# The wavelet stage image by image, in the layout of the tokens

**Profile.** One profiled execution on the slowest core, in us unless ns is written; L12 is line 12 of the kernel. 1 busy time (PEld: TensorE's weight loads), 2 busy tenths in 40 slices (PEclk: granted clock), 3 DMA queues, 4 the chain that ended last, 5 costly groups with the idle time before them and its releaser, 6 DMA issues.

```text
span 154.8 us, 2550 instructions; the slowest of 8 cores (150.8 to 154.8 us)
## 1 busy us (share of the span) xinstructions
PE 112.5 (73%) x852; PEld 78.9 (51%) x852; DVE 113.6 (73%) x298; ACT 66.4 (43%) x142; POOL 50.8 (33%) x67
## 2 busy tenths in 40 slices
PE   0000104929984966789999898999899899899891
PEld 0000103628773833556766466556566366567780
DVE  1489699767299499889767789958995632278893
ACT  3002050001441402185768768657673866832260
POOL 2439929955750605022412600000241026021000
PEclk9999999975899699999999999999999999999999
DMA  4989200600077689753265555115000000000007
GB/s 124 250 265 321 98 0 0 135 0 0 0 205 208 181 181 242 184 166 102 72 173 173 163 148 152 56 49 157 1 4 2 0 4 4 0 0 0 2 4 271
DMA packets 13394, 15.86 MB, mean 102 GB/s; under 512 B 2116, under 2 KB 10436, under 8 KB 13252
## 3 DMA queue, kind: packets, MB, share of 16 engines
q1 hardware_dynamic: 13284, 15.67, 36.2%
q10 hardware_dynamic: 96, 0.02, 0.1%
HBM read 10.34 MB, written 4.19 MB: 94 GB/s over the span
## 4 chain that ended last, share of the span: by engine, by line
PE 52%; DVE 23%; POOL 8%; issue 6%; ACT 5%; DMA 3%; DVEq 0%; ACTq 0%; POOLq 0%
PE ps_o L1042 9%; PE ps_s L1027 8%; DVE negm L810 6%; PE ps_m L1014 5%; PE ps_a L979 4%; PE ps_b L986 4%; DVE prob L658 4%; PE ps_m L1137 3%; DMA img<-x 3%; PE ps_a L972 3%; PE ps_s L1066 3%; PE ps_b L979 2%; PE ps_a L995 2%; DVE res L794 2%; ACT parts L504 2%
## 5 line engine op out<-in xcount | busy, mean ns | idle before, releaser
L810 DVE TENSOR_REDUCE negm<-ps_m 128x2 f32<-128x512 f32 x64 | 41.2, 682 | 12.1 <-PE ps_m L1014 12.1
L575 ACT ACTIVATE prob<-ps_s 128x512 f32<-128x512 f32 x64 | 36.7, 599 | 18.5 <-PE ps_s L1027 18.0
L1014 PE MATMUL ps_m<-ks,qs 96*128 96x256 bf16 x128 | 23.9, 273 | 1.9 <-DVE negm L810 1.8
L1027 PE MATMUL ps_s<-qs,ks 98*128 98x256 bf16 x128 | 24.0, 274 | 1.6 <-ACT prob L575 1.4
L1066 PE MATMUL ps_s<-w_attn,ident 128*128 128x256 f32 x32 | 11.8, 525 | 8.4 <-DVE img L305 8.4
L1042 PE MATMUL ps_o<-prob,vaug 128*32 128x256 f32 x256 | 17.1, 385 | 0.0
L447 POOL TENSOR_TENSOR parts<-res,parts 128x512 bf16<-128x512 f32 x7 | 8.4, 1200 | 24.0 <-ACT parts L504 24.0
L1027 PEld LDWEIGHTS ps_s<-qs,ks 98*128 98x128 bf16 x128 | 10.5, 97 | 10.5 <-ACT prob L575 7.5
L1014 PEld LDWEIGHTS ps_m<-ks,qs 96*128 96x128 bf16 x128 | 11.7, 97 | 6.0 <-DVE negm L810 4.2
L1062 PE MATMUL ps_o<-gpart,blk 128*128 128x10 f32 x4 | 1.0, 315 | 17.8 <-DVE gpart L658 17.8
L1066 PEld LDWEIGHTS ps_s<-w_attn,ident 128*128 128x128 f32 x32 | 8.5, 280 | 10.0 <-issue 8.5
(11 more groups left out here) (148 smaller groups left out, 209.8 us busy)
## 6 DMA issues: line engine op xcount, KB each, us to landing
parts_scratch<-parts SPq DMA_DIRECT2D x8, 256.0 KB, 2.5
qs<-parts_scratch SPq DMA_DIRECT2D x16, 128.0 KB, 2.7
ks<-parts_scratch SPq DMA_DIRECT2D x16, 128.0 KB, 2.7
gw<-gate_w SPq DMA_DIRECT2D x1, 1152.0 KB, 9.7
img<-x SPq DMA_DIRECT2D x2, 512.0 KB, 8.1
h<-img SPq DMA_DIRECT2D x8, 128.0 KB, 2.7
parts_scratch<-parts SPq DMA_DIRECT2D x8, 128.0 KB, 2.3
ks<-parts_scratch SPq DMA_DIRECT2D x16, 64.0 KB, 2.7
```

The costliest lines, as they stand in the source:

```text
L575: act.activation(flat(prob[:, h % 8]), ps_s[h % 2][:], ACT.Exp, scale=SCALE).then_inc(exp_ok, 1)
L810: dve.tensor_reduce(negm[:, i % 2, half, c, 2 * j:2 * j + 2], scores, AX.X, ALU.max, negate=True).then_inc(max_ok, 1)
L1014: last = pe.matmul(ps_m[g % 3][:, j * T:(j + 1) * T], qs[i % 2][0:KS, 2 * pair + j, c * P:(c + 1) * P], ks[i % 2][0:KS, 2 * pair + j], sta ...
L1027: last = pe.matmul(ps_s[h % 2][:, c * T:(c + 1) * T], ks[i % 2][0:KM, h, c * P:(c + 1) * P], qs[i % 2][0:KM, h], start=True, stop=True)
```

**Timings so far.**

| | before |
|---|---|
| time, median of 3 (lowest to highest) | 157.34 us (156.71 to 157.81) |
| time of the profiled execution | 156.63 us |
| its span on the slowest core (all: 150.8 to 154.8) | 154.8 us |
| busy TensorE matmul | 112.5 us, 73% |
| busy VectorE | 113.6 us, 73% |
| busy ScalarE | 66.4 us, 43% |
| busy GpSimd | 50.8 us, 33% |
| HBM traffic | 10.34 MB read, 4.19 MB written |

**Task.**

```python
for _ in range(3):                       # cur = img, 256 x 256
    cur, h, v, d = _dwt2(cur)            # sums and differences of column pairs, then of row pairs
    details.append((h, v, d))
rec = cur * sigmoid(cur.reshape(B, -1) @ Wa + ba)
for (h, v, d), (Wd, bd) in zip(reversed(details), det_params):
    w = softmax(stack([h, v, d], 1).reshape(B, -1) @ Wd + bd)      # three gates per image and level
    rec = _idwt2(rec, h * w0, v * w1, d * w2)
h = rec
h = h + attention(layernorm(h))          # 16 heads of 16, value = key, then Wo and bo
h = h + ternary_linear(layernorm(h))
```

**Modification.** Each image is loaded straight into `h1` with two rows on a partition. The column pairs of all levels and the row pairs of level 1 are taken by VectorE or GpSimd; the row pairs of levels 2 and 3 lie across partitions and are taken by TensorE, as products with matrices of sums and differences (`rows`). VectorE does images 0 and 2, GpSimd images 1 and 3; for the latter ScalarE copies the row sums out of PSUM and adds up the products of the gates. Gates are computed for one image at a time. The inverse writes `h1` in place. The ramp is now one `start()` on each engine and a slot -1 in which the projections of image 2 are placed; those of image 3 lie in slot 0. The maxima of image 1 in slot 0 begin at head 3. Cut to its core:

```diff
-LEVELS = 3
-GI = 2
-NG = NI // GI
-IP = P // GI
...
+HALF = E // 2
+BANDS = [(P, HALF), (P // 2, E // 4), (P // 4, E // 8)]
...
+        def forward_sides(eng, seq, i):
+            x2 = columns(i)
+            eng.tensor_tensor(sd[i][:, 0], x2[:, :, :, 0], x2[:, :, :, 1], ALU.add)
+            seq.link(eng.tensor_tensor(sd[i][:, 1], x2[:, :, :, 0], x2[:, :, :, 1], ALU.subtract))
+        def forward_bands(eng, seq, i):
+            even, odd = sd[i][:, :, 0], sd[i][:, :, 1]
+            eng.tensor_tensor(band[i][:, 0:2], even, odd, ALU.add)
+            seq.link(eng.tensor_tensor(band[i][:, 2:4], even, odd, ALU.subtract))
+            n = HALF // 2
+            a, lo = pairs(band[i][:, 0]), pairs(t2[i][:, 0:n])
+            eng.tensor_tensor(t2[i][:, 0:n], a[:, :, 0], a[:, :, 1], ALU.add)
+            seq.link(eng.tensor_tensor(t2[i][:, n:2 * n], a[:, :, 0], a[:, :, 1], ALU.subtract))
+            eng.tensor_tensor(t2[i][:, 2 * n:2 * n + n // 2], lo[:, :, 0], lo[:, :, 1], ALU.add)
+            eng.tensor_tensor(t2[i][:, 2 * n + n // 2:3 * n], lo[:, :, 0], lo[:, :, 1], ALU.subtract
+                              ).then_inc(t2_ok[i], 1)
+        def inverse(eng, seq, i, u):
+            n = HALF // 2
+            g = gate[:, i]
+            eng.tensor_tensor(x3[i][:], u[:, 3 * n:5 * n].rearrange("p (b j) -> p b j", b=4),
+                              g[:, APPROX:6].unsqueeze(2).to_broadcast([P, 4, n // 2]), ALU.mult)
+            seq.link(eng.tensor_tensor(y2[i][:, 1:4], u[:, 0:3 * n].rearrange("p (b j) -> p b j", b=3),
+                                       g[:, OF_LEVEL[1]].unsqueeze(2).to_broadcast([P, 3, n]), ALU.mult))
+            seq.link(eng.tensor_tensor(x3[i][:, 0:2], x3[i][:, 0:2], x3[i][:, 2:4], ALU.add))
+            a2 = pairs(y2[i][:, 0])
+            eng.tensor_tensor(a2[:, :, 0], x3[i][:, 0], x3[i][:, 1], ALU.add)
+            seq.link(eng.tensor_tensor(a2[:, :, 1], x3[i][:, 0], x3[i][:, 1], ALU.subtract))
+            seq.link(eng.tensor_tensor(y2[i][:, 0:2], y2[i][:, 0:2], y2[i][:, 2:4], ALU.add))
+            a1 = pairs(band[i][:, 0])
+            eng.tensor_tensor(a1[:, :, 0], y2[i][:, 0], y2[i][:, 1], ALU.add)
+            seq.link(eng.tensor_tensor(a1[:, :, 1], y2[i][:, 0], y2[i][:, 1], ALU.subtract))
+            eng.wait_ge(fine_ok, i + 1)
+            eng.tensor_tensor(sd[i][:, :, 0], band[i][:, 0:2], band[i][:, 2:4], ALU.add)
+            seq.link(eng.tensor_tensor(sd[i][:, :, 1], band[i][:, 0:2], band[i][:, 2:4], ALU.subtract))
+            x2 = columns(i)
+            eng.tensor_tensor(x2[:, :, :, 0], sd[i][:, 0], sd[i][:, 1], ALU.add)
+            eng.tensor_tensor(x2[:, :, :, 1], sd[i][:, 0], sd[i][:, 1], ALU.subtract).then_inc(h1_ok[i], 1)
...
-            sp.dma_start(img[0][:], x[0]).then_inc(x_in[0], 16)
-            sp.dma_start(gw[:, GW_SIZE[0]:], gate_w[:, GW_SIZE[0]:]).then_inc(gates_in, 16)
-            sp.dma_start(gw[:, 0:GW_SIZE[0]], gate_w[:, 0:GW_SIZE[0]]).then_inc(gates0_in, 16)
-            sp.dma_start(gbias[:], gate_b).then_inc(gbias_in, 16)
-            sp.dma_start(img[1][:], x[1]).then_inc(x_in[1], 16)
+            def image_in(i):
+                sp.dma_start(h1[:, i].rearrange("p c e -> p (c e)"), x[i]).then_inc(x_in[i], 16)
+            image_in(0)
+            sp.dma_start(gw1[:].rearrange("p k n -> p (k n)"), gate_w1).then_inc(gw1_in, 16)
+            sp.wait_ge(zeroed, 1)
+            sp.dma_start(gw2[0:P:2].rearrange("p k n -> p (k n)"), gate_w2).then_inc(gw23_in, 16)
+            sp.dma_start(gw3[0:P:4], gate_w3).then_inc(gw23_in, 16)
+            sp.dma_start(gbias[:, APPROX:], gate_b).then_inc(gbias_in, 16)
+            image_in(1)
+            image_in(2)
             sp.dma_start(w_attn[:].rearrange("p n c e -> p (n c e)"), attn_w).then_inc(attn_w_in, 16)
+            image_in(3)
             sp.dma_start(w_ffn[:].rearrange("p n c e -> p (n c e)"), ffn_w).then_inc(ffn_w_in, 16)
...
-            def tokens_in(g):
-                sp.wait_ge(rec_ok, g + 1)
-                if g == 0:
-                    sp.wait_ge(rec_pool, 1)
-                for i in range(GI):
-                    for b in range(CB):
-                        first = (i * CB + b) * (IP // CB)
-                        sp.dma_start(h1[:, g * GI + i, :, b * CW:(b + 1) * CW],
-                                     img[g][first:first + IP // CB].rearrange("p (r c e) -> p r c e", c=QC, e=CW)
-                                     ).then_inc(h1_in[g * GI + i], 16)
...
-            pool.wait_ge(x_in[0], 16)
-            forward(pool, seq, 0, 0, POOL_PAIRS).then_inc(fwd0_pool, 1)
-            pool.wait_ge(fwd0_pool, 1)
-            pool.wait_ge(fwd0_dve, 1)
-            pool.wait_ge(gates0_in, 16)
-            size = GW_SIZE[0] // 3
-            pool.tensor_tensor(junk[:, 2 * size:3 * size], coef[0][0][:, 1:4].rearrange("p b r c -> p (b r c)"),
-                               gw[:, 2 * size:3 * size], ALU.mult).then_inc(prod0_pool, 1)
-            pool.wait_ge(x_in[1], 16)
-            forward(pool, seq, 1, 0).then_inc(fwd_done, 1)
-            pool.wait_ge(scaled, LEVELS - 1)
-            pool.wait_ge(back1_ok, 1)
-            back_rows(pool, seq, 0, 0, POOL_PAIRS)
-            back_columns(pool, 0, 0, POOL_PAIRS).then_inc(rec_pool, 1)
-            pool.wait_ge(fwd_done, 1)
-            seq.link(forward(pool, seq, 1, 1))
-            forward(pool, seq, 1, 2).then_inc(fwd_done, 1)
...
+            def fine_product(i, k):
+                pool.tensor_tensor(products[:, k * 3 * HALF:(k + 1) * 3 * HALF],
+                                   band[i][:, 1:4].rearrange("p b j -> p (b j)"), gw1[:, k], ALU.mult
+                                   ).then_inc(prod_ok, 1)
...
+            def start():
+                pool.wait_ge(x_in[1], 16)
+                forward_sides(pool, seq, 1)
+                forward_bands(pool, seq, 1)
+                pool.wait_ge(gw1_in, 16)
+                for k in range(3):
+                    fine_product(1, k)
+                coarse_products(1)
+                pool.wait_ge(x_in[3], 16)
+                forward_sides(pool, seq, 3)
+                rstd(0)
+                pool_inverse(1)
+                forward_bands(pool, seq, 3)
+                rstd(1)
+                low_part(0, 1)
+                pool.wait_ge(gsum_ok[1], 1)
+                for k in range(3):
+                    fine_product(3, k)
+                low_part(1, 0)
+                coarse_products(3)
+                low_part(1, 1)
+                rstd(2)
+                pool_inverse(3)
+                low_part(2, 0)
+                rstd(3)
+                low_part(2, 1)
+                pool.wait_ge(ffn_w_in, 32)
+                add_bias(0)
+                low_part(3, 0)
+                low_part(3, 1)
+                for i in range(1, NI):
+                    add_bias(i)
...
+            def product_sum(i, first, size, scale, n):
+                here = products[:, first:first + size]
+                return act.activation(here, here, ACT.Copy, scale=scale, accum_out=gpart[:, i, n:n + 1])
+            def fine_sum(i, k):
+                act.wait_ge(prod_ok, 5 * (i // 2) + k + 1)
+                product_sum(i, k * 3 * HALF, 3 * HALF, 0.5, OF_LEVEL[0].start + k)
...
             def start():
+                row_maps_ready()
                 dve.wait_ge(x_in[0], 16)
-                forward(dve, seq, 0, 0, DVE_PAIRS).then_inc(fwd0_dve, 1)
-                dve.wait_ge(fwd0_dve, 1)
-                dve.wait_ge(fwd0_pool, 1)
-                for l in range(1, LEVELS):
-                    link(forward(dve, seq, 0, l))
-                dve.wait_ge(gates_in, 16)
-                for n in (9, 6, 7, 8, 3, 4, 5):
-                    gate_product(0, n)
-                dve.wait_ge(gates0_in, 16)
-                for n in (0, 1):
-                    gate_product(0, n, last=(n == 1))
+                forward_sides(dve, seq, 0)
+                forward_bands(dve, seq, 0)
+                fine_products(0)
+                coarse_products(0, ps_s[0])
                 gate_logits(0)
                 gate_values(0)
-                back_top(0)
-                bands_scaled(0, 1)
-                back_rows(dve, seq, 0, 1)
-                back_columns(dve, 0, 1).then_inc(back1_ok, 1)
-                dve.wait_ge(back1_ok, 1)
-                bands_scaled(0, 0)
-                back_rows(dve, seq, 0, 0, DVE_PAIRS)
-                back_columns(dve, 0, 0, DVE_PAIRS).then_inc(rec_ok, 1)
-                dve.wait_ge(fwd_done, 1)
-                dve.wait_ge(gprod, 1)
-                for n in (0, 1, 2):
-                    gate_product(1, n)
+                dve.wait_ge(gate_ok, 1)
+                inverse(dve, seq, 0, ps_s[0])
                 variance1(0)
-                dve.wait_ge(fwd_done, 2)
-                for n in (9, 6, 7, 8, 3, 4, 5):
-                    gate_product(1, n, last=(n == 5))
+                gate_logits(1)
+                dve.wait_ge(x_in[2], 16)
```

(229 more changed lines are left out.)

525 lines of the change are left out of this document (223 added, 302 removed).

**Estimate beforehand.** The prediction took one chain, from an image's first transfer to the first scores, to bound the kernel where the change acts. First scores 3 us earlier plus 2 us of departed projections made 5 us: 152.3 us, range 146 to 159.

**Effect.** Run time went up by 7.7%.

The changed kernel took 168.81 us (median of 4 runs, 168.0 to 170.16) against 157.03 us before (156.48 to 157.81): ratio 1.0767, 95% interval 1.0627 to 1.0906. It is slower by 11.8 us. The profiled execution took 168.0 us, with a span of 166.2 us on its slowest core.

What follows compares the result with a forecast made beforehand.

Steps and rivals of the forecast that it cites:

- Step 1: Start of the kernel: without the relayout transfer, VectorE alone brings image 0's normalised tokens at about 25, 9 us earlier than 33.33.
- Step 2: At the first row maxima, 8 of the 9 us are left; VectorE gets there near 46, before 53.99.
- Step 3: Among the maxima: GpSimd delays image 2's normalisation, VectorE idles 4 us, shared slowing costs 1; first scores at about 63, before 66.30.
- Step 4: From the first scores on: TensorE is full (22.92 of 24 us), and image 2's projections leaving the stage save another 2 us.
- The other side: GpSimd's share of images 1 and 3 runs long, holding images 2 and 3 back 8 us more: about 160 us; slower 0.16.

**Why the prediction was wrong.**

**The main cause.** The change made the kernel 11.8 us slower, 168.8 us against 157.0, mainly through the new order of slots -1 and 0, and next through the wavelet work of image 3 that it put behind the first row maxima. With only the order of those two slots put back and the new wavelet stage kept, the kernel took 159.7 us instead of 168.8, and in the profiled executions, 8.0 us apart, slots 0 and 1 were 8.3 us shorter. With the wavelet work of image 3 left out as well, and 10 unread matmul records added that alone were worth 0.6 us, it took 154.5 us. The wavelet stage itself, up to the first row maxima, won 4.4 us: they began at 49.64 against 53.99. These 4.4 us would make 152.6 us of the 157.0; the 1.9 us left over to 154.5 have no run of their own. Slot -1 has 1.5 us more in that trace (14.3, before 12.8), and the first maxima themselves began at 47.7 to 50.5 in runs that changed nothing ahead of them.

**Step 1: the relayout transfer goes, and image 0 is ready about 9 us earlier, at about 25.** Right in mechanism, with a slip in the sum: from 33.33 to 25 are 8.3 us, not 9. The normalised tokens came at 26.37, 7 us earlier.

**Step 2: 8 of these are left at the first maxima, at 46.** Mis-sized by 3.6 us: 4.4 us were left. With the inverse of image 2 and its gates ahead of the maxima, VectorE reached them at 49.64.

**Step 3: GpSimd holds the norm of image 2 back and costs VectorE 4 us; first scores at 63.** The wait was there as foretold, 3.27 us on VectorE and 4.30 on TensorE, and the first scores came 18.1 us after the first maxima, forecast 17. But it was no cause: with that norm moved forward on GpSimd VectorE no longer waited for it, and in the one run measured (166.3 us) the stage was as long as before the move, 20.2 us against 19.7. Groups of four projection matmuls, 2 us each at the lower clock, took the place of the wait between the maxima passes. GpSimd's inverse, reckoned with its waits at about 10 us an image, took about 7 us for image 1 and 6 for image 3, but before the latter GpSimd stood idle 10.33 us, waiting for the gates of image 3. With the old order put back this stage still took 18.9 us, and 14.3 without image 3's work and with 10 unread matmul records. With these records and the work, TensorE waited 1.95 us for image 3's gate sums, which is gone without the work, and 2.30 us for a ScalarE copy, of which 1.6 stay.

**Step 4, the one that failed: from the first scores on TensorE is full, and the projections that leave are worth 2 us more.** From the first scores to the end the kernel took 9.9 us more, where 2 less were forecast; slots 0 and 1 took 45.7 us instead of 36.8. This step took the busy share of the kernel before as a property of the stage, and it was one of the order. The change starts the maxima passes of image 1 three heads late and puts the second projection of image 3 ahead of their rows. The rows went out at 90.02, and TensorE stood 2.91 us at the first scores of image 1, and then ran 6.7 us at a mean granted 0.51. With the rows taken two heads earlier nothing was won (168.2 and 169.1 us): the wait came 8 us later, 2.13 us at the scores that read the second rows. With that and two moves on GpSimd (167.9 and 168.5 us) the second rows stood in SyncE's queue behind other transfers and TensorE stood 1.87 us there instead. With the old order both slots together were back at 37.4 us and full clock, with no wait of TensorE over 0.6 us. With image 3's work left out and the changed order kept they took 44.0 us.

**The other side.** The prediction's rival gave 160 us, by GpSimd's share taking longer than reckoned and holding back images 2 and 3. The direction was right and the mechanism only in part: image 3's work does hold the kernel up, by 4 to 5 us, but GpSimd's own operations were not longer than reckoned: it stood idle 10.33 us for the gates of image 3, which ScalarE, TensorE and VectorE finish. The rival left out the order of slot 0, and the clock. Longer busy time of TensorE's matmuls is 6.2 of the 15.8 us by which slots -1, 0 and 1 grew, in the account of the two traces. No run took the clock alone away over these slots, so how much it would give back by itself stays open, as does which of the moves weighs most: the old order was put back on TensorE, VectorE, ScalarE and SyncE's queue at once.

The Trainium skill, Perfetto Trace Analysis, section Tensor Engine Instruction, says that ScalarE, VectorE and GpSimd take their instructions strictly in order. For ScalarE this case's trace agrees. With the old order and 10 unread matmul records, ScalarE began to issue the maxima rows at 60.96, which took 1.87 us, the scalings of image 3 started at 62.88, and the copy that TensorE waited for at 63.77, behind both.

**What to carry to other kernels.**

A gain ahead of a tightly interleaved stage can be lost by a new order of that stage, so change the one and then the other, and time them apart: here the new stage in the old order was 9 us faster than both together, and still 2.9 us slower than the kernel before. That a stage is nearly full says nothing of its length in another order; here it was set by the order in which results were asked for. So for each operation moved, ask which transfer or bank behind it becomes late. Filling one wait, or removing the largest one, told little here, where another wait or queue stood right behind it.

**What the runs showed of the hardware.**

- A wait of 2.9 us on TensorE cost more than itself: the next 6.7 us ran without a gap at a granted 0.51, and the matmul pairs of the scores and of the maxima followed each other at 0.43 us in place of 0.22.
- 28 unread matmul records over 6.2 us kept the clock up over a wait (the first group of four projection matmuls behind it took 1.13 us instead of 2.07), and 8 us later, at 63.8, such a group again took 2.07 us.
- Each sum on ScalarE had a read of its accumulator behind it, 0.19 us long: a sum over 32 elements took 0.21 us and its read about as long.
- A VectorE operation on 128x12 elements, 0.17 us at its three other places, took 1.29 us at 17.19 while a GpSimd product of 1.40 us that began at 17.06 was running.
